# Three self attentions as pipelines over tiles, and one decoder job taken behind the maximum

## The diff under test

`self_attention` is written anew as one pipeline over all 8 tiles, without rounds. Per step TensorE works on three tiles at once: projections of tile it, scores of it-1, values and output of it-2, through a ring of two PSUM banks. Query blocks hold two heads, and score tiles stand with the queries (of two heads) on the partitions, 32 matmuls of 32 columns a tile instead of 8 of 256, with no transpose before the softmax. Values are computed once per block of 32 partitions: each sequence's 32 rows of values are projected four times, to four partition blocks (32 matmuls of 256 columns a tile instead of 2), so that no masked copies and no masked sums are needed. The value product is 64 matmuls of 16 columns a tile instead of 32 of 64; its result has tokens on the partitions and is transposed by TensorE before the output projection (not in the gated case). The gate projection of L0_attn also has tokens on the partitions; the bias of values in L3_ffn is added after the attention. The head gates of L3_ffn are computed for four tiles in one set of operations, and the outputs are kept in SBUF until then. In the decoder, VectorE takes the job D3 in the next unit, after that unit's maximum. The diff below leaves out the other new jobs of TensorE (projections, rotation, norms, turning, output), the steps of ScalarE and VectorE that take them, and the head gates. Layouts of `gamma`, `decay` and the bias rows follow.

```diff
+def self_attention(E, tag, w, bq=None, bk=None, rope=None, unit_norm=False, query_scale=None, decay=None, bv_row=None, gate_row=None,
+                   bv_cols=None, bo=None, heads_gate=None):
...
+    SC, VAL, RING, RB = 0, 2, 6, 2
...
+    kinds = ["qk", "v0"] + (["rot"] if rope else []) + ["v1"] + (["gate"] if gated else []) + ["n"] + (["norm"] if norms else [])
+    jobs = [("n", 0)]
+    for step in range(NG):
+        jobs += [(k, step + (k == "n")) for k in kinds if k != "n" or step + 1 < NG]
...
+                def job(kind, g):
+                    n = number[kind, g]
+                    o = bank(n)
+                    if n >= RB:
+                        pe.wait_ge(s[evacuated[n - RB][0]], evacuated[n - RB][1])
...
+                    elif kind in ("v0", "v1"):
+                        for half in range(2):
+                            j = 2 * (kind == "v1") + half
+                            for c in range(DC):
+                                for b in range(4):
+                                    last = mm(o[LQ * b:LQ * (b + 1), half * D:(half + 1) * D], nT[:, g % 2, c, LQ * j:LQ * (j + 1)], wv[:, c], start=c == 0, stop=c == DC - 1)
...
+                def scores(g):
+                    pe.wait_ge(s["qblk_ready"], g + 1)
+                    if g:
+                        pe.wait_ge(s["shifted" if decay is None else "pT_ready"], g)
+                    for c in range(DC):
+                        for j in range(GB):
+                            for r in (0, 2, 1, 3):
+                                rows = slice(32 * r, 32 * (r + 1))
+                                last = mm(ps[64 * (r % 2):64 * (r % 2 + 1), SC + r // 2, (GB * c + j) * LQ:(GB * c + j + 1) * LQ], qblk[rows, g % 2, c, j],
+                                          qk[rows, g % 2, 2 + c, LQ * j:LQ * (j + 1)], start=True, stop=True)
+                    last.then_inc(s["scores_done"], 1)
+                def values(g):
+                    pe.wait_ge(s["pT_ready"], g + 1)
+                    wait_evacuated(pe, "v1", g)
+                    if g:
+                        pe.wait_ge(s["attn_ready" if gated else "y_taken"], g)
+                    for c in range(DC):
+                        for t in range(2):
+                            for turn in range(4):
+                                for b in range(4):
+                                    j, h = (b + turn) % 4, 8 * c + 4 * t + b
+                                    rows, at = slice(LQ * b, LQ * (b + 1)), (8 * t + GB * c + j) * LQ
+                                    last = mm(ps[LQ * j:LQ * (j + 1), VAL + b, (2 * c + t) * 16:(2 * c + t + 1) * 16], pT[rows, g % 2, at:at + LQ],
+                                              V[rows, g % 3, j, 16 * h:16 * (h + 1)], start=True, stop=True)
+                    last.then_inc(s["pv_done"], 1)
...
+                job("n", 0)
+                for it in range(NG + 2):
+                    if tile_in(it):
+                        job("qk", it)
+                    if tile_in(it - 1):
+                        scores(it - 1)
+                    if tile_in(it):
+                        job("v0", it)
+                        if rope:
+                            job("rot", it)
+                    if tile_in(it - 2):
+                        values(it - 2)
+                    if tile_in(it):
+                        job("v1", it)
+                        if gated:
+                            job("gate", it)
+                    if tile_in(it - 2) and not gated:
+                        turned(it - 2)
+                    if tile_in(it + 1):
+                        job("n", it + 1)
+                    if tile_in(it) and norms:
+                        job("norm", it)
+                    if tile_in(it - 2) and not gated:
+                        output(it - 2)
...
+                def shift(g):
+                    dve.wait_ge(s["scores_done"], g + 1)
+                    both = ps[:, SC:SC + 2, 0:8 * LQ].rearrange("p t (a k) -> p t a k", k=LQ)
+                    if decay is not None:
+                        for t in range(2):
+                            last = v.tensor_tensor(probs[:, g % 2, t].rearrange("p (c j) k -> p c j k", c=DC), both[:, t].rearrange("p (c j) k -> p c j k", c=DC),
+                                                   decay[:, t].unsqueeze(2).to_broadcast([P, DC, GB, LQ]), ALU.mult)
+                        link(last)
+                        if g >= 2:
+                            dve.wait_ge(s["pv_done"], g - 1)
+                        v.transpose(pT[:, g % 2], probs[:, g % 2].rearrange("p t a k -> p (t a k)")).then_inc(s["pT_ready"], 1)
+                        return
+                    link(v.tensor_reduce(top[:], both, AX.X, ALU.max))
+                    v.tensor_tensor(probs[:, g % 2], both, top[:].unsqueeze(3).to_broadcast([P, 2, 8, LQ]), ALU.subtract).then_inc(s["shifted"], 1)
+                def divide(g):
+                    dve.wait_ge(s["exp_done"], g + 1)
+                    link(v.tensor_reduce(total[:], probs[:, g % 2], AX.X, ALU.add))
+                    link(v.reciprocal(total[:], total[:]))
+                    link(v.tensor_tensor(probs[:, g % 2], probs[:, g % 2], total[:].unsqueeze(3).to_broadcast([P, 2, 8, LQ]), ALU.mult))
+                    if g >= 2:
+                        dve.wait_ge(s["pv_done"], g - 1)
+                    v.transpose(pT[:, g % 2], probs[:, g % 2].rearrange("p t a k -> p (t a k)")).then_inc(s["pT_ready"], 1)
...
+                def two_heads(g):
+                    for m in range(DC):
+                        last = v.tensor_tensor(qblk[:, g % 2, m].rearrange("p j (h q) -> p j h q", h=2), qk[:, g % 2, m].rearrange("p (j q) -> p j q", j=GB).unsqueeze(2).to_broadcast([P, GB, 2, LQ]),
+                                               E.c("qmask32").unsqueeze(1).unsqueeze(3).to_broadcast([P, GB, 2, LQ]), ALU.mult)
+                    last.then_inc(s["qblk_ready"], 1)
...
+                statistics(0)
+                statistics(1)
+                normalise(0)
+                normalise(1)
+                statistics(2)
+                for it in range(NG + 3):
+                    if tile_in(it - 1):
+                        shift(it - 1)
+                    if tile_in(it - 3) and not gated and heads_gate is None:
+                        take_output(it - 3)
+                    if heads_gate is not None and it - 3 in (GB - 1, NG - 1):
+                        gate_heads((it - 3) // GB)
+                    if tile_in(it) and bv_row is not None:
+                        take_values("v0", it)
+                    if tile_in(it) and rope:
+                        rotate(it)
+                    if tile_in(it) and norms:
+                        square(it)
+                    if tile_in(it) and bv_row is not None:
+                        take_values("v1", it)
+                    if tile_in(it) and gated:
+                        gate_input(it)
+                    if tile_in(it - 1) and decay is None:
+                        divide(it - 1)
+                    if tile_in(it - 2) and gated:
+                        gated_sum(it - 2)
+                    if tile_in(it + 2):
+                        normalise(it + 2)
+                    if tile_in(it + 3):
+                        statistics(it + 3)
+                    if tile_in(it):
+                        if norms:
+                            scale(it)
+                        two_heads(it)
...
+                take("n", 0)
+                for it in range(NG + 3):
+                    if tile_in(it):
+                        take("qk", it)
+                    if tile_in(it - 3) and heads_gate is not None:
+                        keep_output(it - 3)
+                    if tile_in(it - 1) and decay is None:
+                        exponentials(it - 1)
+                    if heads_gate is not None and it - 3 in (GB - 1, NG - 1):
+                        exponentiate_odds((it - 3) // GB)
+                    if tile_in(it):
+                        take("v0", it)
+                    if tile_in(it - 2) and not gated:
+                        heads(it - 2)
+                    if tile_in(it):
+                        take("v1", it)
+                        if gated:
+                            wait_evacuated(act, "gate", it)
+                            a(gate[:, it % 3], gate[:, it % 3], ACT.Silu).then_inc(s["gate_ready"], 1)
+                    if tile_in(it - 2) and not gated:
+                        turned(it - 2)
+                    if tile_in(it + 1):
+                        take("n", it + 1)
+                    if tile_in(it) and norms:
+                        take("norm", it)
...
-                for it in range(N * U):
+                put_off = []
+                for it in range(N * U + 1):
                     step, u = it // U, it % U
                     if ca_unit(it):
                         maxima(*ca_unit(it))
+                    for a in put_off:
+                        take(*a)
```

(169 more changed lines are left out.)

283 lines of the change are left out of this document (101 added, 182 removed).

## What the kernel has to compute

```python
# L0_attn: rotary, retention-like: decay in place of softmax, and a gate
q, k, v = rot(x @ Wq + bq), rot(x @ Wk + bk), x @ Wv + bv
out = silu(x @ Wg + bg) * ((q @ k.T) * decay @ v)          # per head
# L1_attn: rotary, q and k scaled to unit norm per head, softmax
out = softmax(norm(rot(q)) @ norm(rot(k)).T) @ v @ Wo + bo
# L3_ffn: q normalised, + query_embedding, * softplus(temperature); softmax;
h = softmax(q_scaled @ k.T / sqrt(hd)) @ v
gates = softmax(h @ Wr.T + br); top 3 of 15;  sw = softmax(h @ Ws.T + bs)
out = (h * (sum of the shared and the three routed gates)) @ Wp.T + bp
```

## The kernel as it stood

| | |
|---|---|
| median of 3 runs | 4970.48 us (4964.34 to 4972.18) |
| the profiled execution's own time | 4964.92 us |
| its span in the profile | 4963.1 us |
| TensorE (PE) busy | 4067.5 us, 82% |
| VectorE (DVE) busy | 2762.5 us, 56% |
| ScalarE (ACT) busy | 1843.2 us, 37% |
| GpSimd (POOL) busy | 309.1 us, 6% |

### One profiled run, no edit

One profiled execution on the slowest core, in us unless ns is written; L12 is line 12 of the kernel. 1 busy time (PEld: TensorE's weight loads), 2 busy tenths in 40 slices (PEclk: granted clock), 3 DMA queues, 4 the chain that ended last, 5 costly groups with the idle time before them and its releaser, 6 DMA issues. The chain is left out here.

```text
span 4963.1 us, 96221 instructions
## 1 busy us (share of the span) xinstructions
PE 4067.5 (82%) x39298; PEld 3091.8 (62%) x39298; DVE 2762.5 (56%) x5782; ACT 1843.2 (37%) x5011; POOL 309.1 (6%) x562
## 2 busy tenths in 40 slices
PE   6985993999999999999999995459588776877763
PEld 4764882777777777777777774358355576555433
DVE  3446113676677666766776665721367645244457
ACT  1221321444444444444444442112266443254421
POOL 0000001000000000000000000010211000000000
PEclk9996996999999999999999997769799888988876
DMA  3210472001101111111111000038444200000000
GB/s 123 67 54 6 167 283 90 27 25 45 47 25 45 47 39 31 47 41 48 37 32 58 27 18 8 0 140 297 154 144 156 71 0 24 17 19 26 1 1 9
DMA packets 116873, 309.78 MB, mean 62 GB/s; under 512 B 29352, under 2 KB 75625, under 8 KB 92017
## 3 DMA queue, kind: packets, MB, share of 16 engines
q1 hardware_dynamic: 113392, 295.62, 17.6%
q0 software_dynamic: 3072, 8.39, 0.5%
HBM read 289.02 MB, written 14.94 MB: 61 GB/s over the span
## 5 line engine op out<-in xcount | busy, mean ns | idle before, releaser
L2214 ACT ACTIVATE layers_probs<-banks,layers_negmax 128x257 f32<-128x257 f32 x768 | 357.6, 471 | 1073.1 <-DVE layers_negmax L2101 1071.8
L1945 PE MATMUL banks<-ctx_tiles,weights_a 128*128 128x257 f32 x1536 | 405.1, 387 | 0.0
L1951 PE MATMUL banks<-weights_a,ctx_tiles 128*128 128x256 f32 x1536 | 379.0, 379 | 0.0
L2101 DVE TENSOR_REDUCE layers_negmax<-banks 128x2 f32<-128x514 f32 x384 | 262.3, 683 | 116.5 <-PE banks L2006 116.4
L1951 PEld LDWEIGHTS banks<-weights_a,ctx_tiles 128*128 128x128 f32 x1536 | 284.5, 190 | 35.2
L1945 PEld LDWEIGHTS banks<-ctx_tiles,weights_a 128*128 128x128 f32 x1536 | 273.9, 193 | 46.4 <-issue 18.9
L2006 PE MATMUL banks<-layers_KT,layers_qblk 32*64 32x257 f32 x3072 | 257.1, 404 | 12.2 <-ACT layers_probs L2214 9.5
L2014 PEld LDWEIGHTS banks<-const,layers_probs 128*128 128x128 f32 x1536 | 164.0, 143 | 150.3 <-issue 150.2
L2014 PE MATMUL banks<-const,layers_probs 128*128 128x128 f32 x1536 | 256.9, 291 | 0.0
L2081 DVE TENSOR_TENSOR layers_V<-banks,rows_a 128x256 f32<-128x256 f32 x384 | 157.9, 417 | 127.8 <-PE banks L1951 127.7
L2219 ACT COPY layers_pT<-banks 128x512 f32<-128x512 f32 x384 | 223.5, 582 | 3.3 <-PE banks L2014 3.3
(11 more groups left out here) (711 smaller groups left out, 8503.0 us busy)
## 6 DMA issues: line engine op xcount, KB each, us to landing
ctx_tiles<-in_ctx SPq DMA_DIRECT2D x65, 1028.0 KB, 4.9
weights_a<-in_L_w SPq DMA_DIRECT2D x44, 1024.0 KB, 5.3
l2x_B<-positions SPq DMA_DIRECT2D x32, 1280.0 KB, 5.9
weights_b<-in_L_w SPq DMA_DIRECT2D x32, 1024.0 KB, 6.6
weights_c<-in_L_w SPq DMA_DIRECT2D x16, 1024.0 KB, 7.4
weights_b<-in_L_xattn_w SPq DMA_DIRECT2D x12, 1024.0 KB, 7.4
l0x_key_rows<-in_ctx_rows SPq DMA_DIRECT2D x32, 256.0 KB, 2.6
ctx_tiles<-in_ctx_keys SPq DMA_DIRECT2D x32, 256.0 KB, 2.8
```

The source lines that it names most:

```text
L1945: last = mm(o[:, 0:LK], ca_wk[:, c, m * P:(m + 1) * P], E.ctx[:, tile % 2, c, j * LK:(j + 1) * LK], start=c == 0, stop=c == DC - 1)
L1951: last = mm(o[:, 0:D], E.ctx[:, tile % 2, c, first:first + P], ca_wv[:, c], start=c == 0, stop=c == DC - 1)
L2101: v.tensor_reduce(negmax[:, k % 2], ps[:, 0:2, 0:LK], AX.X, ALU.max, negate=True).then_inc(s["max_ready"], 1)
L2214: a(probs[:, cc, j, t], ps[:, t, 0:LK], ACT.Exp, bias=negmax[:, k % 2, t:t + 1], accum_out=totals[:, cc, t, j:j + 1]).then_inc(s["exp_done ...
```

## Expected

TensorE was taken to bound the decoder and, after the change, the self attentions. 4970 us less 65 (decoder) less 50 (attentions) gave about 4855 us, range 4810 to 4905.

## Measured

Faster: a run takes 2.9% less time than it did.

| | before | after |
|---|---|---|
| median | 4968.87 us | 4823.84 us (4823.21 to 4826.55) |
| ratio, 95% interval | | 0.971 (0.9693 to 0.9727) |
| span in the profile | 4963.1 us | 4821.1 us |

The changed kernel is 145 us faster, 2.9%. First, the page after: busy time and instructions of each engine.

What follows compares the result with a forecast made beforehand.

Steps and rivals of the forecast that it cites:

- The decoder: Decoder layers: with the feed-forward job behind the maximum, it starts some 3 us sooner; 65 us gained of 78.4 us wait.
- The three attentions: Three self attentions: TensorE becomes the bound at some 14 us per tile; 432 us become 381, 50 us gained.
- the score and value matmuls: Self attentions: more, smaller score and value matmuls add an estimated 1.5 us per tile.
- The value projections: Self attentions: values per partition block are 32 matmuls, 4.3 us per tile in place of about 1.
- The fill: Self attentions: fill and drain of the pipeline, an estimated 15 us for each of the three.
- Overlap or lighter arithmetic: Self attentions: dropped work and overlapped tiles together make TensorE the bound; no separate size for either.
- The way to end slower: Attention pipelines: TensorE stays at its lower clock, near 22 us per tile, about 5046 us; chance of slower 0.04.

## Afterwards

### Why the prediction was right, and where its terms were off

The forecast was 4855 us with a range of 4810 to 4905; 4823.84 us was measured. The main cause of the 145 us gained: TensorE is no longer kept waiting by steps of VectorE that stand ahead of what it needs. 78 us come from the self attentions, where TensorE now works on three tiles at once and VectorE has less to do (432 us before, 353 after, with TensorE idle for 70 us of it in place of 209), and 67 us from one job in the decoder that moved behind the maximum of scores (2138 us before, 2071 after).

**The decoder, forecast 65 us, measured 67.** The step read from the trace was that VectorE worked on the feed-forward output and two layer norms until 1534.35 us while the scores had been there since about 1531.2, and that TensorE's stall of 1.72 us per tile, 78.4 us in all, hung on that. With only this job moved and the attentions as before the kernel took 4903.45 us against 4972.3, 69 us less, so the mechanism held: the maximum now starts 0.7 us after the start of its score matmuls, in place of 3.8. The Trainium skill, "PSUM — Partial Sum Buffer", Engine vs sequencer instructions, says that ScalarE's and VectorE's queues are strict FIFO; the trace agrees, as the finished scores waited some 3 us behind the norms.

Two things inside that term were not foreseen, and they partly cancel. The stall was not simply removed: the wait for the K copies fell from 78.4 to 3.0 us, but one of 25.3 us for ScalarE's transposed copies came one unit later, since the norm of the moved job now makes the next maximum late. Against that, TensorE's busy time in the decoder fell by 16 us (2047 to 2031) for the same matmuls. Before, the granted clock fell to its lower level behind 12 of the 46 stalls (such a step took 46.4 us in place of 44.8); after, between the first and the last step, it never does. Why it was those 12, with stalls of the same 1.7 us behind the others, is not shown. So 78.4 - 3.0 - 25.3 + 16 is 66 us. The forecast had put 65 for a wait of 78.4 us without a working, so that it came within 2 us is in part luck.

The order of the norms, not the place of the feed-forward job, was the larger lever. With the job left in place and only the second halves of the norms put behind the next maximum the old kernel took 4852.42 us, 120 us less than before; at the boundary of steps those six operations then fill VectorE's wait for the value matmul.

**The three attentions, forecast 50 us, measured 78.** The step was that TensorE becomes the bound, at some 14 us a tile plus 15 us of fill and drain each. It does become the bound: with the value projections done twice, 78 us of added TensorE time made these stages 73 us longer. But the tile was mis-sized: TensorE is busy for 283 us in the three stages, 11.8 us a tile, and a tile takes 11.9 us in the middle of L1_attn, where 14 was forecast.

The term that was mis-sized is the one for the score and value matmuls. The forecast kept what they took before and added 1.5 us a tile. They had taken 75 us in the three stages, 3.1 us a tile, so that makes 4.6 us; after the change they take 61 us, 2.5 a tile. That is 2.1 of the 2.3 us by which the tile was too long, for two reasons. Their time before had been measured in stages with a granted clock of 0.71 to 0.76, that is with part of the matmuls at 1.2 GHz: one tile's eight score matmuls took 1.93 us there or 1.07, by the level. A pipeline that keeps TensorE busy runs most of them at 2.4 GHz (1.00 in the tile of 11.9 us, 0.83 to 0.92 over the stages). And at the better clock the new ones take 1.13 + 1.26 = 2.4 us a tile where the old ones took 1.07 + 1.10 = 2.2, so that some 0.2 us is added and not 1.5. The value projections were sized well (4.3 us forecast, 1.94 + 1.93 measured).

The fill was undersized: 24 tiles of 11.9 us are 286 of the 353 us, which leaves 22 us for each attention and not 15. Of that 8 to 10 us are TensorE's wait for the first layer norm, and in L3_ffn some 5 us are the tile in which it waits for VectorE's head gates. So one error of some 50 us (24 x 2.1) on the tile and one of some 20 us the other way on the ends give about the 28 us between 50 and 78.

The value projection in four partition blocks shows how four 32-wide outputs share the array. A set of 16 matmuls of 256 columns takes 1.87 us from its start to that of the next work, so 32 take 3.7 us, while two of the same length at full width took 0.86 us before from start to start, so that 32 one after the other would be about 14 us. The Trainium skill, "TensorE: Matmul & The Clock Gate", Why this matters for your kernels, says that outputs at different blocks of 32 partitions run concurrently; the trace agrees, by a factor of about 3.7.

**Overlap or lighter arithmetic.** The forecast named both as what makes TensorE the bound of the attentions. With the new arithmetic and one tile at a time the three stages took 539 us, longer than the old kernel's 432 in rounds of four tiles, although VectorE was busy for 207 us in place of 328. So with one tile at a time the lighter arithmetic does not gain, and the gain needs the overlap. Whether it would gain in rounds of four tiles as before was not run, and neither was the reverse, the old arithmetic in the new pipeline. VectorE's 328 us are 13.7 us a tile, above TensorE's 11.9, so by that estimate it would be VectorE that sets the period there; with the same 67 us for the ends the stages would take about 395 us. By this estimate the overlap alone is worth about half of the 78 us, and the other half needs the lighter arithmetic too.

**The way to end slower** was that TensorE stays at its lower clock, at near 22 us a tile. That figure had no working: 14 us times 1.93 / 1.07 is 25. It did not happen in the pipeline. It did in part in the kernel with one tile at a time, where TensorE waits between the steps of a tile (4.7 us before the values in L1_attn): the clock was 0.65 to 0.82, the scores of a tile in L1_attn took 1.93 us in place of 1.13, and the whole 5010.8 us.

### What to carry to other kernels

When an engine takes its work in order, look at what stands ahead of the one result that the bounding engine waits for, and put what nobody waits for behind it, best where that engine would idle anyway; compare several places, since a moved job can delay the next unit. Before a stage's busy time is used as the floor of a pipeline, bring it to the clock that the pipeline will have. Lighter arithmetic on one engine can show in the time only when tiles overlap enough that the work of an engine, and not the chain of one tile, sets the period.

### What was not expected of the hardware

- Putting only the second halves of the layer norms behind the next maximum gained 120 us, against 69 us for moving the feed-forward job. A step went from 44.8 us to 42.7 us, 2.1 us, though the idle time that the trace names was 1.72 us: a stall also costs the overlap of the matmuls around it. Before, the start of the stalled matmul came 2.74 us after the start of the one ahead of it (1534.26 and 1537.00), and in the run of matmuls before it the starts are 0.86 us apart, so the stall cost 1.88 us. What is left is that the clock no longer falls: 12 of the 46 stalls were followed by a stretch at the lower level, which made the step 1.6 us longer. 48 steps of 2.1 us and 11 of 1.6 us are 118 of the 120 us.
- The clock is part of the gain. In L1_attn TensorE's records went from 880 to 2272, and its busy time only from 82 to 100 us, with the clock from 0.76 to 0.89 and many of the added matmuls side by side on different blocks of 32 partitions.
